# The last expert's step of a routed MLP: other order, halves apart, one scatter made plain

**Profiler page.** One profiled execution on the slowest core, in us unless ns is written; L12 is line 12 of the kernel. 1 busy time (PEld: TensorE's weight loads), 2 busy tenths in 40 slices (PEclk: granted clock), 3 DMA queues, 4 the chain that ended last, 5 costly groups with the idle time before them and its releaser, 6 DMA issues.

```text
span 480.7 us, 7804 instructions
## 1 busy us (share of the span) xinstructions
PE 459.8 (96%) x2493; PEld 391.9 (82%) x2493; DVE 329.0 (68%) x724; ACT 255.6 (53%) x379; POOL 209.6 (44%) x175
## 2 busy tenths in 40 slices
PE   2899899999999999999999999999999999999994
PEld 1477777878888888888888999999999999999983
DVE  6689779998896854388649776766666766667520
ACT  4764443546554453452436576566556666666531
POOL 0513433655444365434176535444425444442242
PEclk9999999999999999999999999999999999999999
DMA  8644765666665344272469989998879998887545
GB/s 297 192 168 124 232 230 160 223 232 217 229 203 213 140 127 138 79 89 28 60 164 201 297 268 281 278 282 260 258 203 259 255 273 262 256 256 232 109 59 73
DMA packets 29164, 95.02 MB, mean 198 GB/s; under 512 B 4816, under 2 KB 5328, under 8 KB 28624
## 3 DMA queue, kind: packets, MB, share of 16 engines
q0 software_dynamic: 17040, 43.66, 37.0%
q1 hardware_dynamic: 11808, 50.98, 31.2%
q10 hardware_dynamic: 288, 0.01, 0.0%
HBM read 67.50 MB, written 28.70 MB: 200 GB/s over the span
## 4 chain that ended last, share of the span: by engine, by line
PE 87%; DVE 5%; DMA 5%; issue 1%; ACT 1%; POOL 1%; POOLq 0%; DVEq 0%
PE psG L1277 48%; PE psY L1277 28%; PE psT L1282 7%; DMA out<-xh_sb,idx 3%; PE psG L1535 1%; DMA front<-in_x,idx 1%; DMA tok_i<-in_ids 1%; PE psY L1294 1%; PE psG L1306 1%; DVE stats L929 1%; ACT front L569 1%; DVE xh_sb L902 0%; POOLq L81 0%; DVE stats L936 0%; DVE arena L907 0%
## 5 line engine op out<-in xcount | busy, mean ns | idle before, releaser
L1277 PE MATMUL psY<-arena 128*128 (+1 forms) x372 | 91.1, 395 | 1.6 <-DVE arena L907 1.6
L1277 PEld LDWEIGHTS psY<-arena 128*128 128x128 f32 x372 | 68.7, 188 | 16.4 <-issue 2.4
L498 POOL DMA_INDIRECT ht<-out,idx x32 | 33.6, 1051 | 64.9 <-PE psT L1282 49.1
L1277 PE MATMUL psY<-slot,arena 128*128 128x512 f32 x240 | 58.9, 395 | 0.0
L1052 DVE TENSOR_TENSOR slot<-raw,slot 128x1536 fp32r<-128x1536 f32 x25 | 43.9, 1757 | 19.7 <-ACT slot L624 19.6
L1277 PE MATMUL psG<-arena 128*128 x228 | 57.0, 399 | 0.0
L1052 DVE TENSOR_TENSOR arena<-raw,arena 128x1536 fp32r<-128x1536 f32 x24 | 42.0, 1758 | 17.3 <-ACT arena L624 17.3
L1277 PEld LDWEIGHTS psY<-slot,arena 128*128 128x128 f32 x240 | 44.2, 188 | 9.3 <-DVE arena L1237 0.2
L1277 PE MATMUL psG<-arena,slot 128*128 128x512 f32 x216 | 51.4, 392 | 0.0
L1277 PEld LDWEIGHTS psG<-arena 128*128 128x128 f32 x228 | 41.5, 188 | 8.6 <-issue 0.4
L1277 PEld LDWEIGHTS psG<-arena,slot 128*128 128x128 f32 x216 | 40.1, 188 | 8.2
(11 more groups left out here) (228 smaller groups left out, 801.7 us busy)
## 6 DMA issues: line engine op xcount, KB each, us to landing
raw<-in_w SPq DMA_DIRECT2D x51, 768.0 KB, 5.7
padded<-xh_sb SPq DMA_DIRECT2D x19, 256.0 KB, 2.2
raw<-in_ctx_t SPq DMA_DIRECT2D x2, 1024.0 KB, 8.7
ht<-in_ctx_t SPq DMA_DIRECT2D x1, 1024.0 KB, 11.6
xh_sb<-in_ctx_t SPq DMA_DIRECT2D x1, 1024.0 KB, 7.9
out<-log_sb SPq DMA_DIRECT2D x4, 256.0 KB, 8.1
ht<-out,idx POOLq DMA_INDIRECT x32, 4.4
xb<-in_x,idx POOLq DMA_INDIRECT x19, 4.1
```

The lines of the kernel that those rows point to most:

```text
L498: pool.indirect_dma_start(ht[:, n, :], None, halves_of_out, slots(e * NA + a, 0)).then_inc(g_here[n], 16)
L1277: ins = pe.matmul(ps, left[a], right[b], start=n == 0 and m == 0, stop=n == total - 1 and m == 2)
```

**Timings so far.**

| what | value |
|---|---|
| time, median of 3 | 482.13 us (481.55 to 482.85) |
| span of the profiled execution | 480.7 us |
| TensorE busy in the span | 459.8 us, 96% |
| mean granted TensorE clock | 0.998 |
| TensorE busy in 457 to 474 us of the span | 16.60 of 17.00 us |
| TensorE busy in 474 to 481 us | 0 |
| GpSimd busy in 474 to 481 us | 2.32 us |

**Task.**

```python
x = x + tanh(g_xattn) * selected_expert_ffn(layernorm(x), token_ids, ctx)      # stage 1
# stage 2: shared MLP and router; stage 3: 16 experts of at most 256 token pairs each
h = silu(einsum('ecd,eid->eci', buf, W1)) * einsum('ecd,eid->eci', buf, W3)
out = einsum('eci,edi->ecd', h, W2)
y = (out[e, posc] * (w * valid)[:, None]).reshape(T, 2, D).sum(axis=1)
x = x + tanh(g_ffn) * (y + shared)
```

**Patch.** The last expert's step becomes a function of its own on TensorE, ScalarE and VectorE. TensorE first makes the down products of expert 14, then those of the last expert: up products of half 0, `first_up`, transposition of half 0, up products of half 1, and the down products of half 0 and then of half 1. Copies of the hidden values are made half by half. GpSimd gathers the output rows of half 1 once expert 14's accumulations have landed; VectorE multiplies the half's products by the slot weights and adds these rows in one operation; GpSimd then scatters the sums plainly. Half 0 is still accumulated.

```diff
+        END = E2 - 1
+
+        def stage3(eng, step, last_step):
             for e in range(3):
                 step(e, e % 2, e)
             with eng.Fori(0, E2 // 2 - 3) as i:
                 step(eng.snap(i * 2 + 3), 1, None)
                 step(eng.snap(i * 2 + 4), 0, None)
-            for e in range(E2 - 3, E2):
+            for e in range(E2 - 3, END):
                 step(e, e % 2, e)
+            last_step(END, END % 2)
+
+        def rest_half(ap, a):
+            return ap.rearrange("p (c n) -> p c n", c=2)[:, :, a * P:(a + 1) * P]
...
-            for e in range(E2):
+            for e in range(END):
                 add(e)
                 if e + 5 < E2:
                     gather(e + 5)
                 if e in DRAINED:
 
                     pool.drain()
+
+            def add_last():
+
+                for b in range(NA):
+                    pool.wait_ge(added[b], END * 16)
+                pool.wait_ge(g_ps, (END - 1) * NA + 1)
+                pool.indirect_dma_start(ht[:, 0, :], None, halves_of_out, slots(NQ - 1, 1)).then_inc(last_here, 16)
+                pool.wait_ge(y3_ready, END * NA + 1)
+                pool.indirect_dma_start(halves_of_out, slots(NQ - 2, 1), y3[END % 2][:, 0, :], None,
+                                        compute_op=ALU.add).then_inc(added[0], 16)
+                pool.wait_ge(last_ready, 1)
+                pool.indirect_dma_start(halves_of_out, slots(NQ - 1, 1), y3[END % 2][:, 1, :],
+                                        None).then_inc(added[1], 16)
+
+            add_last()
...
+            def last_step(e, r):
+                def silu(n, dst, src):
+                    act.wait_ge(up3_ps, e * NI + n + 1)
+                    if n == 0:
+                        act.wait_ge(hid3, e * NI)
+                    act.activation(dst, src, ACT.Silu).then_inc(silu3, 1)
+
+                def high_half(a):
+                    act.wait_ge(rest_gT, e + a + 1)
+                    act.activation(rest_half(hid[:, r, 0, CAP:NI * CAP], a), rest_half(psG[3][:, :], a),
+                                   ACT.Copy).then_inc(hid3_hi, 1)
+
+                rows3(e - 1, 1 - r, 0, e - 1)
+                act.wait_ge(y3_ps, e * NA - NA)
+                split(e + 1, 2, 1 - r)
+                rows3(e - 1, 1 - r, 1, e - 1)
+                silu(0, rest_of(s_sb, 0), psG[1][:, 0:REST])
+                silu(1, s_sb[:, 0:CAP], psG[0][:, 0:CAP])
+                high_half(0)
+                act.wait_ge(hid3, e * NI + 2)
+                act.activation(hid[:, r, 0, 0:CAP], gu[:, 0:CAP], ACT.Copy).then_inc(hid3_hi, 1)
+                silu(2, rest_of(s_sb, 1), psG[2][:, 0:REST])
+                high_half(1)
+                rows3(e, r, 0, e)
...
+            def last_step(e, r):
+                def gate_rest(a, n):
+                    dve.wait_ge(silu3, e * NI + n + 1)
+                    if n == 0:
+                        dve.wait_ge(rest_gT, e)
+                    dve.tensor_tensor(rest_of(gu, a), rest_of(s_sb, a), psG[1 + a][:, REST:2 * REST],
+                                      ALU.mult).then_inc(hid3, 1)
+
+                def low_half(a, n):
+                    dve.wait_ge(hid3_hi, e * 2 + n + 1)
+                    dve.tensor_tensor(rest_half(hid[:, r, 1, CAP:NI * CAP], a), rest_half(psG[3][:, :], a),
+                                      as_f32(rest_half(hid[:, r, 0, CAP:NI * CAP], a)), ALU.subtract).then_inc(hid3_lo, 1)
+
+                split(e + 1, 2, 1 - r)
+                gate_rest(0, 0)
+                dve.wait_ge(silu3, e * NI + 2)
+                dve.wait_ge(hid3_lo, e * 2)
+                dve.tensor_tensor(gu[:, 0:CAP], s_sb[:, 0:CAP], psG[0][:, CAP:2 * CAP], ALU.mult).then_inc(hid3, 1)
+                low_half(0, 0)
+                dve.wait_ge(hid3_hi, e * 2 + 2)
+                dve.tensor_tensor(hid[:, r, 1, 0:CAP], gu[:, 0:CAP], as_f32(hid[:, r, 0, 0:CAP]),
+                                  ALU.subtract).then_inc(hid3_lo, 1)
+                gate_rest(1, 2)
+                low_half(1, 2)
+                dve.wait_ge(y3_ps, e * NA + NA)
+                dve.wait_ge(last_here, 16)
+                dve.scalar_tensor_tensor(y3[r][:, 1, :], psY[1][:, :], w_slot[:, NQ - 1:NQ], ht[:, 0, :],
+                                         ALU.mult, ALU.add).then_inc(last_ready, 1)
...
                     pe.wait_ge(w_lo[m], e + 2)
                 rest_up(e, r, 0, known)
                 rest_up(e, r, 1, known)
-                if known != E2 - 1:
-                    first_up(e, r, known)
-                    gathered(e + 1, 1 - r, False)
+                first_up(e, r, known)
+                gathered(e + 1, 1 - r, False)
                 last = None if known is None else known - 1
-                if known != E2 - 1:
-                    rest_transposed(e, known)
+                rest_transposed(e, known)
                 if known == 0:
                     pe.wait_ge(y2_copied, NJ - 1)
                     to_slots(0, psY[0], q_w, r2_whot, 3 * NQ)
@@ -1554,25 +1598,40 @@
                     down(NJ - 1)
                 else:
                     down3(e - 1, r, 0, last)
-                    if known == E2 - 1:
-
-                        rest_transposed(e, known)
                     down3(e - 1, r, 1, last)
-                if known == E2 - 1:
-                    first_up(e, r, known)
-
-                    pe.wait_ge(w_lo[2], e + 2)
-                    pe.wait_ge(hid3_lo, e * 2 + 1)
-                    out3(e, 1 - r, 0, range(NI - 1), known)
-                    out3(e, 1 - r, 1, range(1), known)
-                    pe.wait_ge(hid3_lo, e * 2 + 2)
-                    out3(e, 1 - r, 0, range(NI - 1, NI), known)
-                    out3(e, 1 - r, 1, range(1, NI), known)
+
+            def last_step(e, r):
+                def half_transposed(a, n):
+                    pe.wait_ge(hid3, e * NI + n + 1)
+                    pe.wait_ge(hid3_lo, e * 2)
+                    for c in range(2):
+                        o = c * CAP + a * P
+                        s = H0 + a * CAP + c * P
+                        ins = pe.transpose(psG[3][:, o:o + P], gu[:, s:s + P], ident)
+                    ins.then_inc(rest_gT, 1)
+
+                down3(e - 1, r, 0, e - 1)
+                down3(e - 1, r, 1, e - 1)
+                pe.wait_ge(g_lo, (e + 1) * NA)
+                for m in range(2):
+                    pe.wait_ge(w_lo[m], e + 2)
+                rest_up(e, r, 0, e)
+                first_up(e, r, e)
+                half_transposed(0, 0)
+                rest_up(e, r, 1, e)
+                pe.wait_ge(w_lo[2], e + 2)
+                pe.wait_ge(hid3_lo, e * 2 + 2)
+                out3(e, 1 - r, 0, range(NI - 1), e)
+                half_transposed(1, 2)
+                out3(e, 1 - r, 0, range(NI - 1, NI), e)
+                out3(e, 1 - r, 1, range(1), e, (0, 1, 2))
+                pe.wait_ge(hid3_lo, e * 2 + 3)
+                out3(e, 1 - r, 1, range(1, NI), e, (0, 1, 2))
 
```

More of the change, by code:

```diff
@@ L269, in gated_layer @@
         added = [sem(f"added{n}") for n in range(2)]
+        last_here, last_ready = sem("last_here"), sem("last_ready")
         block = stack.enter_context(nc.Block())
@@ L317, in had @@
             return known is None or (known > FIRST and 0 <= known - 1 + k < NT)
-        def stage3(eng, step):
+        END = E2 - 1
+        def stage3(eng, step, last_step):
             for e in range(3):
@@ L731, in step @@
             def step(e, r, known):
-                more = known is None or known + 1 < E2
                 last = None if known is None else known - 1
@@ L739, in silu @@
                     act.activation(dst, src, ACT.Silu).then_inc(silu3, 1)
[L741 to L753, removed]
+                split(e + 2, 1, r)
                 silu(0, rest_of(s_sb, 0), psG[1][:, 0:REST])
@@ L758, in step @@
                 silu(1, rest_of(s_sb, 1), psG[2][:, 0:REST])
[L759 to L764, removed]
+                silu(FIRST3, s_sb[:, 0:CAP], psG[0][:, 0:CAP])
+                gathered(e + 1)
+                act.wait_ge(rest_gT, e + 1)
+                act.activation(hid[:, r, 0, CAP:NI * CAP], psG[3][:, :], ACT.Copy).then_inc(hid3_hi, 1)
                 if known == 0:
                     rows(NJ - 1)
-                if more:
-                    high_first()
+                act.wait_ge(hid3, e * NI + FIRST3 + 1)
+                act.activation(hid[:, r, 0, 0:CAP], gu[:, 0:CAP], ACT.Copy).then_inc(hid3_hi, 1)
                 if known is None or known + 3 <= E2:
@@ L771, in step @@
                 if known != 0:
-                    for a in range(0 if more else 1, NA):
+                    for a in range(NA):
                         rows3(e - 1, 1 - r, a, last)
[L774 to L778, removed]
+            def last_step(e, r):
[16 more added lines that the diff above has]
+                act.wait_ge(hid3, e * NI + 2)
+                act.activation(hid[:, r, 0, 0:CAP], gu[:, 0:CAP], ACT.Copy).then_inc(hid3_hi, 1)
```

(30 more changed lines are left out.)

**Effect.** Run time stayed within half a per cent, down by 0.26%.

| | before | after |
|---|---|---|
| time, median (range), 16 runs each | 482.64 us (481.36 to 483.77) | 481.16 us (480.37 to 482.56) |
| time of the profiled execution | not listed | 481.30 us |
| span of the profiled execution | 480.7 us | 479.5 us |
| TensorE busy | 459.8 us | 459.7 us |
| mean granted TensorE clock | 0.998 | 0.999 |

The ratio after to before is 0.9974, with a 95% interval of 0.9965 to 0.9982: 1.25 us less (0.0026 x 482.64), between 0.9 and 1.7. The medians themselves lie 1.5 us apart. The time is inside the range given, and most of the interval lies within the 0.3% that was called "no change".

The account below looks back on a forecast made before the run. TensorE was taken to bound the kernel up to its last product (473.6 us), the tail behind it to act: 0.3 from earlier issue plus 1.2 to 1.5 from the plain scatter, so 480.4 of 482.13; predicted 480.5 us, range 479.5 to 482.1.

Parts of the forecast that it names:

- The chance of 0.6 on a gain of over 0.3%: Whole kernel: faster by over 0.3% was given 0.6, within 0.3% 0.32, slower 0.08.
- TensorE bounds up to its last product, and the same matmuls in another order end at the same time: Up to the last product: TensorE stays gapless for the last expert and still ends at 473.6 us.
- Half 0 leaves the path: Tail: half 0's sum is complete at 471.4, its accumulation issued at 472.6 and landed at 477.6, off the path.
- Issue of the last scatter at 474.8, with a delay by the gather of at most 0.7: Tail: half 1's scatter issued near 474.8; a gather delay of 0.3 half likely, costing at most 0.7.
- The chain ahead of the gather: GpSimd: expert 14's accumulations wait for 13's and land at 470.0; gather starts at 470.1, rows come at 473.5 to 474.5.
- The forecast's way to a slower kernel: Tail: accumulations 5.7 twice, gather 4.4, scatter 3.8 or more; span ends at 481.2, time 482.6 us; slower given 0.08.
- A plain scatter lands 3.5 to 3.8 us after its issue: Last scatter, quiet tail: plain form lands in 3.5 to 3.8 us instead of 5.0, gaining 1.2 to 1.5.
- 0.3 us gained in the new order by an issue at 474.8 instead of 475.08: Half 1's tail: one VectorE pass of about 0.7 us replaces ScalarE's, GpSimd is free at its end; 0.3 gained.

**Why the prediction was right in direction and size, and which of its terms missed.**

The kernel became faster by 1.25 us (ratio 0.9974, interval 0.9965 to 0.9982; medians 482.64 and 481.16 us), where 1.6 was forecast. The chance of 0.6 on a gain of over 0.3% leaned to the wrong side of that line: the measured gain is 0.26%, and its interval (0.18 to 0.35%) reaches over the line. TensorE's work and its end are as before (its last products end at 473.3 us of the span, 473.6 before), so nearly all that was gained inside the changed step lies in the few microseconds behind the products.

**The main cause.** The kernel ends when its last scatter has landed. Half 1's scatter became plain and lands 2.7 us after its issue instead of 5.0, but its issue moved from 475.1 to 476.2, as VectorE had to wait for the gathered rows: 2.3 gained on the landing, 1.1 lost on the issue, 1.2 gained on the span, of which 0.2 lies ahead of the changed step. With the last scatter made accumulating again and nothing else changed, the kernel took 484.09 us, and that scatter landed 5.0 us after an issue at the same 476.2: it is the plain form that pays for the wait.

The new order is what the gain can't do without. Gather, VectorE's pass and plain scatter in the old order gave a ratio of 1.0000 (0.9988 to 1.0013), since there the gather could start only at 473.1 instead of 471.6 and VectorE only at 476.6 instead of 475.2. The new order with both halves accumulated took 481.22 us, ratio 0.9977 (0.9966 to 0.9989): half 0's accumulation goes 0.8 us earlier, GpSimd is free when ScalarE has evicted half 1, and the last issue comes at 474.5 instead of 475.1. By these times the order does nearly all alone, and gather and plain scatter add nothing that could be resolved; by the traces the tail, from the last step's first matmul to the end of the span, shrinks by 0.4 us with the order alone and by 1.0 with both. The one trace of the order alone is of an execution 0.9 us slower than its median. How the gain divides between the parts stays open; that the order gains by itself, and that the gather part gains nothing without it, is shown by the times, the second to within 0.12%.

Point by point:

- *TensorE bounds up to its last product, and the same matmuls in another order end at the same time:* right. The last products ended at 473.3 in the trace after and at 473.6 before; 0.2 of the difference comes from the stages ahead.
- *Half 0 leaves the path:* right. Its accumulation was issued at 472.9, behind the gather, and landed 4.8 later, 1.2 us ahead of the last scatter. It is not harmless, though: with the gather made early, from rows that nobody writes, the last scatter was issued only 1.9 us behind it (3.3 in the changed kernel) and landed after 3.7 us instead of 2.7; with half 0's accumulation left out besides, it was 2.7 again.
- *Issue of the last scatter at 474.8, with a delay by the gather of at most 0.7:* this is the step that failed. It came at 476.19, 1.4 us later. The chain ahead of the gather (the accumulations of expert 13, then those of expert 14, then the gather) was named, but sized with 0.1 us from a landing to GpSimd's next issue; the trace shows 0.78 (462.95 to 463.73) and 0.80 (470.78 to 471.58), and the second accumulation landed in 5.2 instead of 5.0. So the gather went at 471.58 and not at 470.1. Its own 3.5 us were those of the quicker of the two cases. In the trace VectorE sat idle for 3.8 us until the gathered rows came, and started at 475.17, 1.9 us after the products had ended. The forecast's way to a slower kernel ran through the same chain, but by longer landings (5.7 us twice, 4.4 for the gather); they were 5.1, 5.2 and 3.5, and what came on top was the time from a landing to the next issue.
- *A plain scatter lands 3.5 to 3.8 us after its issue:* too slow; it took 2.7. The median of 3.8 came from scatters of 4 KB rows in stage 1, beside other transfers; which of the two makes them longer no run separates. The error of 0.8 to 1.1 us here cancels most of the one above, so that the sum came out near is in part luck.
- *0.3 us gained in the new order by an issue at 474.8 instead of 475.08, as GpSimd is free by then:* it was free, and with both halves accumulated the issue came even earlier, at 474.50. What that is worth is not settled: the tail was 0.4 shorter in the trace, and by the times the gain was 1.1 us.

What was lost on the wait can't simply be had back. With the gather taken early from rows that nobody writes, VectorE started at 473.5, 1.7 us earlier, but the tail was only 0.6 us shorter: GpSimd was still issuing half 0's accumulation, and the plain scatter's rows, due at 476.2, moved only when those of the accumulation were through at 477.0. Two waits overlap there, and removing the longer one uncovers the other.

The Trainium skill, page "DMA: Bandwidth & Descriptors", bears on both landings. Its section "Anatomy of one DMA — SWDGE (gpsimd) path" fits a DMA by 2.0 us plus its bytes over 436e3 per us, which is an estimate of 2.6 us for 256 KB; the trace agrees for the plain scatter of the changed kernel (2.7), while the accumulating one took 5.0. Its section "Queues, rings and completion order" says, in a paragraph on the queues of SyncE and ScalarE, that a completion increment lands only after every earlier write of the same DMA engine, across its queues. By that, a plain scatter behind an accumulation can't report before it: in the kernel with the early gather the accumulation landed at 477.7 and the scatter at 478.5, which fits. But the increment alone doesn't account for the scatter's 3.7 us: it reported 0.8 us after the accumulation, and its rows themselves had moved late, from 477.0 to 478.0.

**What to carry to other kernels.**

When the last write of a kernel is an accumulating scatter, gathering the old rows, adding on an idle engine and scattering plainly trades a long landing (5.0 us here) for a short one (2.7) and a wait on every earlier write to those rows. In this kernel it gained nothing in the old order, and on top of the new order nothing that the times resolve; test the order alone first, as it is the simpler change. Size such a chain with what the trace shows from a landing to the next issue (0.8 us here, 0.1 in the forecast); links of some tenths each decide a gain of this size. And read which of two waits is the second longest before spending effort on the longest.

**What the runs showed of the hardware.**

- An accumulating indirect scatter of 128 rows of 2 KB occupies GpSimd for 1.54 us and landed 4.7 to 5.3 us after its issue in these tails (one of 6.0 in the kernel without half 0's accumulation); the plain one occupies it for 0.99 us and landed after 2.7 to 2.8 us. A gather of the same size landed after 3.4 to 3.5 us where no accumulation was under way, and after 4.4 and 4.7 us where it read rows of the weights, issued 1.85 us behind an accumulation.
- A plain scatter issued 3.2 to 3.3 us behind such an accumulation still landed after 2.7 to 2.8 us (in the changed kernel, and with the gather in the old order); issued 1.9 us behind, it landed after 3.7 us.
- GpSimd starts a DMA 0.27 us after the event it waits for in some places (ScalarE's or VectorE's end in the changed kernel) and 0.78 to 0.81 us after it in others (the landings at 462.95 and 470.78 in the changed kernel, and VectorE's end in the kernel without half 0's accumulation). In the places looked at, the short one goes with a wait that is the first behind the previous DMA, the long one with a wait that stands behind others. This pattern was not tested by a run of its own.
